# A vision tower on one core: GpSimd's addition to the router's sum moved from the end of one batch into the next

**Profile.** How to read it: one execution, slowest core, us unless ns; L and a number is a source line. 1 busy time by engine, 2 the same in 40 slices (tenths; PEclk the granted TensorE clock), 3 DMA queues, 4 the chain that set the end, 5 groups by cost and what they waited for, 6 DMA issues and landing times.

```text
span 369.4 us, 7950 instructions
## 1 busy us (share of the span) xinstructions
PE 347.6 (94%) x2690; PEld 167.6 (45%) x2690; DVE 270.9 (73%) x583; ACT 199.8 (54%) x404; POOL 132.8 (36%) x201
## 2 busy tenths in 40 slices
PE   3889999999999999999999999799999999999985
PEld 2665335445545545545545655445454333333321
DVE  3221966979989989989999999968735467666662
ACT  0124547547657657567567678665855333445310
POOL 7042120644643643652652653724605600000000
PEclk9999999999999999999999999999989999999999
DMA  6999650910900900900000000000000011110012
GB/s 149 221 218 206 137 108 2 198 32 30 199 3 18 209 1 4 220 3 0 0 2 3 2 0 2 1 2 2 1 3 0 2 30 28 30 28 13 20 30 57
DMA packets 28991, 20.44 MB, mean 55 GB/s; under 512 B 12280, under 2 KB 28832, under 8 KB 28960
## 3 DMA queue, kind: packets, MB, share of 16 engines
q1 hardware_dynamic: 28352, 19.91, 26.9%
q10 hardware_dynamic: 608, 0.12, 0.2%
HBM read 17.93 MB, written 2.10 MB: 54 GB/s over the span
## 4 chain that ended last, share of the span: by engine, by line
PE 82%; DVE 5%; issue 4%; ACT 4%; POOL 2%; DMA 1%; SPq 0%; DVEq 0%; POOLq 0%; ACTq 0%
PE Sp L1417 13%; PE Sp L1564 7%; PE MM L1701 7%; PE PTB L1429 6%; PE PTB L1679 6%; PE MM L1472 6%; PE MM L1346 6%; PE MM L1349 5%; PE MM L1480 3%; PE MM L1323 2%; PE MM L1327 2%; PE Sp L1295 2%; PE PTB L1395 1%; POOL st L481 1%; PE Sp L1721 1%
## 5 line engine op out<-in xcount | busy, mean ns | idle before, releaser
L1417 PE MATMUL Sp<-eT,G 64*64 64x512 f32 x512 | 64.0, 600 | 0.2 <-issue 0.2
L451 POOL TENSOR_SCALAR_AFFINE_SELECT EP<-EP 128x128 f32<-128x128 f32 x64 | 23.0, 360 | 103.9 <-ACT EP L656 103.9
L593 ACT ACTIVATE PT<-PTB 128x512 f32<-128x512 f32 (+3 forms) x88 | 38.7, 484 | 27.2 <-PE PTB L1429 24.6
L950 DVE TENSOR_SCALAR_CACHE_REDUCE EP<-Sp,sr 128x1024 f32<-128x1024 f32 x32 | 40.3, 1279 | 4.9 <-PE Sp L1417 4.8
L950 DVE TENSOR_SCALAR_CACHE_REDUCE SN<-Sp,sr 128x1024 f32<-128x1024 f32 x32 | 39.9, 1277 | 2.6 <-PE Sp L1417 2.6
L1417 PEld LDWEIGHTS Sp<-eT,G 64*64 64x64 f32 x512 | 18.6, 133 | 30.5 <-issue 30.2
L1244 DVE SCALAR_TENSOR_TENSOR EP<-PTB,negc,PTd 128x512 f32<-128x512 f32 x28 | 19.7, 747 | 14.0 <-PE PTB L1679 14.0
L1472 PE MATMUL MM<-PT,e 128*64 128x512 f32 (+3 forms) x168 | 29.9, 491 | 0.0
L960 DVE SCALAR_TENSOR_TENSOR SN<-SN,EP 128x384 f32<-128x384 f32 (+7 forms) x32 | 27.4, 855 | 3.4 <-POOL EP L451 2.1
L1564 PE MATMUL Sp<-E2T,W1f 64*64 64x512 f32 x224 | 29.8, 628 | 0.0
L960 DVE SCALAR_TENSOR_TENSOR EP<-EP 128x128 f32<-128x128 f32 (+7 forms) x32 | 27.3, 853 | 2.1 <-ACT EP L659 1.9
(11 more groups left out here) (342 smaller groups left out, 687.1 us busy)
## 6 DMA issues: line engine op xcount, KB each, us to landing
XW<-in_x_dram SPq DMA_DIRECT2D x6, 1024.0 KB, 10.3
X<-in_x_dram SPq DMA_DIRECT2D x6, 1024.0 KB, 9.6
out_dram<-xc SPq DMA_DIRECT2D x8, 256.0 KB, 2.6
XW<-in_x_dram SPq DMA_DIRECT2D x2, 576.0 KB, 7.5
X<-in_x_dram SPq DMA_DIRECT2D x2, 576.0 KB, 14.6
XW<-in_x_dram SPq DMA_DIRECT2D x2, 448.0 KB, 11.2
X<-in_x_dram SPq DMA_DIRECT2D x2, 448.0 KB, 14.0
EP<-in_L_tok_W_dram SPq DMA_DIRECT2D x2, 144.0 KB, 3.5
```

The lines of the kernel that those rows point to most:

```text
L451: pool.affine_select(out=blk_, in_=blk_, compare_op=ALU.is_ge, fill=0.0, base=0, pattern=[[-1, 128]], channel_multiplier=1).then_inc(tri_d ...
L593: return act.activation(dst, src, ACT.Copy)
L950: dve.tensor_scalar(W4[p % 4], Sp[p % 2][:, :], -SCALE, sr[q][:, place(t), 0:1], ALU.mult, ALU.min, accum_out=negm[q][:, t:t + 1]).then_in ...
L1417: ins = pe.matmul(Sp[p % 2][64 * s:64 * s + 64, CH * c:CH * c + CH], G[q][rows, 128 * t + 64 * s:128 * t + 64 * s + 64], eT[q][rows, :], **ON)
```

**Timings so far.**

- measured time, median of 3 runs: 370.95 us (369.96 to 372.10)
- span of the profiled execution: 369.4 us
- TensorE busy: 347.6 us, 94%
- VectorE busy: 270.9 us, 73%
- ScalarE busy: 199.8 us, 54%
- GpSimd busy: 132.8 us, 36%
- chain that ended last: TensorE 82%, VectorE 5%, issue 4%, ScalarE 4%, GpSimd 2%
- `feat_sum` (line 488): 6 times, 1.45 to 2.11 us, from 96.7 to 236.4 us

**Reference program.**

```python
h = _L0_tok_ref(x, W)                       # 8 batches x 1024 tokens x 64
h = concat([cls_tok, h], axis=1)
h = h + _L0_attn_ref(_layernorm(h), WQ, WK, WV)   # softmax(QK/8) under a triangle, then @V
e = _layernorm(h)
feat = jnp.mean(e, axis=0)                  # mean over the 8 batches, for every token
w = softmax(feat @ Wr + br)                 # router weights, from that mean
y = experts(e)                              # 8 experts: three layers each
h = h + einsum('bfed,fe->bfd', y, w)
```

**Patch.**

`feat_sum` leaves the end of `pairs`. In batch b it now adds batch b-2, between `add_class(b-1, 1)` and `tri(b, 4)`. Batch 1 has nothing to add, so its `pairs` is written out ahead of the loop with `feat=False`, and the loop begins with batch 2; the sixth addition stands in the last batch. The number of additions and their operands are the same.

```diff
-            def pairs(b, down=False):
+            def pairs(b, down=False, feat=True):
                 ln1_rstd(b + 1)
                 tri(b, 2)
                 tri(b, 3)
 
                 add_class(b - 1, 1)
+                if feat:
+                    feat_sum(b - 2)
                 tri(b, 4)
                 add_tokens(b - 1, 1)
                 tri(b, 5)
...
                 tri(b + 1, 0, down)
                 tri(b + 1, 1, down)
                 add_tokens(b, 0)
-                feat_sum(b - 1)
 
...
                 tri(b, 2, True)
                 tri(b, 3, True)
                 add_class(b - 1, 1)
+                feat_sum(b - 2)
                 tri(b, 4, True)
                 add_tokens(b - 1, 1)
                 tri(b, 5, True)
...
             tri(1, 1)
+            pairs(1, feat=False)
             with pool.Fori(0, NB // 2 - 2) as j:
-                pairs(2 * j + 1)
                 pairs(2 * j + 2)
-            pairs(NB - 3)
+                pairs(2 * j + 3)
             pairs(NB - 2, down=True)
             last_batch(NB - 1)
```

**Effect.** Change in run time: -0.43%.

| | before | changed |
|---|---|---|
| measured time, median | 370.96 us (368.31 to 374.60) | 368.52 us (367.85 to 371.83) |
| span of the profiled execution | 369.4 us | 366.3 us |
| VectorE busy | 270.9 us | 265.0 us |
| GpSimd busy | 132.8 us | 130.6 us |
| `feat_sum` (line 488) | 1.45 to 2.11 us | 1.27 us each |

The ratio of the times is 0.9957 (95% interval 0.9939 to 0.9974), 0.43% faster. Lines of the program behind line 495 stand two higher in the changed kernel: line 968 is now 970, 960 is 962, 950 is 952, 1429 is 1431.

The account below looks back on a forecast made before the run. TensorE was taken to bound the steady batches, so only the step into the last batch counted: VectorE early by 1.03 us, or 1.56 with the mask. Of this 1.3 us was counted, giving 369.6 us, range 368.2 to 371.2.

Parts of the forecast that it names:

- The main cause: Step into the last batch: the GpSimd addition delays VectorE's line 968, ScalarE's copy behind it, and TensorE, idle 1.79 us.
- In the steady batches TensorE sets the pace, and nothing is won.: Steady batches: TensorE is busy all 28.00 us of a batch, GpSimd 14.17; VectorE or GpSimd wins shorten nothing.
- 1.03 us for the small operation.: Step into the last batch: line 968 takes 0.18 us instead of 1.21, making VectorE 1.03 us earlier.
- Up to 0.53 us more: Step into the last batch: mask takes 1.08 us instead of 1.61, VectorE 1.56 us early in all; part may stay.
- The sum of 1.3 us.: Step into the last batch: 1.3 us counted and expected to last, of at most 1.79 us TensorE idle time.
- The new place costs little: Ahead of the fifth triangle: GpSimd idles 2.28 us there, and the addition's longest time is 2.11 us.
- The feared stretching of the addition: New place: addition drawn out to 3.14 us, triangle 0.86 us late in six batches, about 376 us; slower by over 0.5%: 0.06.
- The forecast of 369.6 us.: Whole kernel: 369.6 us, 1.3 below before, range 368.2 to 371.2; within 0.5% has a chance of 0.66.

**Why the prediction was right, and where its terms were off.**

The main cause is the one that the prediction named. At the step into the last batch GpSimd's addition of 512 columns held up a VectorE operation of four columns, which took 1.21 us in place of 0.15; ScalarE's copy of the turned tile stands behind it, and TensorE idled 1.79 us in place of 0.74. Moving the addition won 1.05 us there. Moving that one addition alone gave 0.15 and 0.73 us; putting it alone back gave 1.21 and 1.79 us; putting half of its columns back gave 0.67 and 1.25 us. The stretch from the start of batch 6 to this step takes 30.28 to 30.30 us with every addition in its old place, 30.00 or 30.01 with this one put back, 29.47 with half of it, 29.23 with this one alone moved and 28.95 in the changed kernel; no two traces with the additions in the same places differ by more than 0.02 us. In the traces laid side by side, what TensorE has gained or lost there is unchanged 30 us later, and only lost granted clock adds to it: in the kernel before and the changed one the distance is 1.80 us at 239 us and at 268 us.

Point by point:

- *In the steady batches TensorE sets the pace, and nothing is won.* It held: between 14 and 209 us the two kernels keep the same distance, although VectorE's busy time in one batch fell from 25.85 to 24.87 us. It did not hold for batch 6, where TensorE also runs an expert layer and waits for others: there the fifth of the six additions had held up the same small operation, 1.21 us against 0.15. VectorE, late by that, then began a mask ahead of GpSimd's addition of tokens, which lasted 1.26 us in place of 0.72, and TensorE's wait for a copy behind it was 0.65 us against 0.36. The prediction held that only the step into the last batch counts, and had no term for these 0.29 us.
- *1.03 us for the small operation.* It measured 1.06 us.
- *Up to 0.53 us more, since the mask of 896 columns ahead of it would run undisturbed; about half of that was counted.* This is the step that failed: the mask took 1.61 us before and after. GpSimd's addition of tokens, which had not moved, begins 0.06 us ahead of it in both kernels; that this is what slows it was not tested apart. The prediction saw that other addition beside the mask, and still counted half.
- *The sum of 1.3 us.* On the path it is 1.05 + 0.29 = 1.34 us. It is right in size by luck, because the counted part of the mask (0.27 us) and the missing term of batch 6 (0.29 us) cancel.
- *The new place costs little, as GpSimd idles 2.28 us there.* It costs nothing: the addition takes 1.27 us, less than anywhere in its old place (1.45 to 2.11 us), with VectorE reading PSUM beside it, and 1.76 us of idle time are left in a steady batch. The feared stretching of the addition beside VectorE, to 3.14 us in its new place, did not come.
- *The forecast of 369.6 us.* The median is 368.52 us, 2.44 below before. The ratio of 0.9957 makes the gain 1.6 us, with an interval of 1.0 to 2.3 us that holds the 1.34.

What the 1.34 us do not settle is the rest of the median's 2.44 us. In the trace of the kernel before TensorE's granted clock was 0.50, 1.2 in place of 2.4 GHz, from 271 to 274 us, behind a stretch of narrow router products and short waits, and 1.21 us were lost there; in the two traces of the changed kernel it stayed at 2.4 GHz through the same work. In all eight other traces, of variants and of the kernel before, it fell late too: in seven between 267 and 279 us, and in one at 239 us, right behind the idle time. With the one addition moved alone it fell as well, and the time of that kernel was 1.0002 (0.9975 to 1.0029) of the time before in spite of its 1.05 us, so the gain on the path is shown by the traces and not by the time of that kernel. Half filling the idle time changed neither the time (1.0025, 0.9983 to 1.0068) nor made executions at full clock more frequent (2 of 12 against 11 of 52). So the clock's part is not explained by the idle time, and why the changed kernel loses less to it (a mean clock of at least 0.999 in 15 of 32 executions, against 12 of 52 before) stays open. Executions at a mean clock of 1.0 differ by only 0.2 us between the two kernels (368.26 and 368.08 us); there is no trace of one with the addition in its old place. The traces' beginnings vary by 1.9 us, so that such executions could be the ones that begin early. An estimate agrees: the trace with the sixth addition put back that began earliest, at 12.45 us, spans 368.9 us, of which it lost 2.9 against the changed kernel where its clock fell; without that it would span 366.0 us, hold-up included, and the executions of this kernel at full clock span 365.9 to 366.4. That is argued and not shown. Among executions at a mean clock of 0.995 the changed kernel is 2.0 us faster (368.3 against 370.35 us), more than the 1.34, and that too stays open.

**What to carry to other kernels.**

A VectorE operation of four columns that takes 1.2 us, as here, is mostly waiting: look for a GpSimd operation beside it that ends when it ends. Such a hold-up shows as busy time and not as a wait, and it counts only where a copy that TensorE needs stands behind it; a place for the GpSimd work beside VectorE operations that read PSUM was free here (1.27 and 1.28 us). A gain of a third of a per cent is read from the distance of the same TensorE work in two traces, place by place; the times, with starts that vary by 1.9 us and lost clock of 1.2 us and more, hardly show it.

**What the runs showed of the hardware.**

- VectorE and GpSimd take turns, whole operation by whole operation, when both read two operands from SBUF. An addition of 512 columns takes 1.27 us in its new place and 2.11 us beside a mask of 896 columns; the next VectorE operation then lasts until it ends. Of 256 columns it takes 0.73 us in the new place and 1.57 us there. Whichever begins second is the one drawn out: where an addition of tokens begins 0.06 us ahead of a mask of 640 columns they take 0.72 and 1.35 us, where it begins 0.15 us behind it 1.26 and 0.82. The Trainium skill, page "SBUF — State Buffer", section "SBUF: two separate sides", says that the two engines' shared port pair "is an **exclusive lock**, not a bandwidth split", taken by whichever starts first for its whole instruction, and that VectorE operations with two SBUF inputs take part in it. The traces agree, with 0.15, 0.67 and 1.21 us for no, 256 and 512 columns, and with 1.28 us, unslowed, for VectorE's reads of PSUM.
- In nine of eleven traces the granted clock fell to 0.50 between 239 and 279 us. Where that lasted 3 to 4 us, TensorE's last turn came 1.3 us later against the changed kernel in five traces and 1.7 us in a sixth; where it lasted some 7 us, 2.9 us in three. The lack of one fall was worth about as much as the change.
